# Gathers of a graph layer issued in two halves per tile by GpSimd

**Trace summary.** The page is one execution under the profiler, slowest core; times in us unless marked ns, Lnnn a source line. Parts: engine busy times, 40 slices in busy tenths (PEclk is TensorE's granted clock), DMA queues, the critical chain, the costliest instruction groups (busy, mean ns, idle before and its releaser), DMA issues.

```text
span 545.0 us, 14085 instructions
## 1 busy us (share of the span) xinstructions
PE 495.5 (91%) x4600; PEld 344.0 (63%) x4600; DVE 493.9 (91%) x1100; ACT 397.8 (73%) x762; POOL 306.4 (56%) x511
## 2 busy tenths in 40 slices
PE   3786999999989999899998999899998999989991
PEld 2444677667665677566775677567765677657761
DVE  3786999999999999999999999999999999998994
ACT  5843577569985888858985888867986699655854
POOL 2744563557645784457736674467826575557600
PEclk9988999999999999999999999999999999999996
DMA  7684444665737655666527654677477642022102
GB/s 255 186 216 88 130 103 127 158 149 115 135 100 185 155 137 125 143 181 132 145 67 200 152 140 101 142 184 167 107 111 199 148 109 60 4 69 55 43 2 78
DMA packets 84455, 69.52 MB, mean 128 GB/s; under 512 B 56291, under 2 KB 72934, under 8 KB 84326
## 3 DMA queue, kind: packets, MB, share of 16 engines
q1 hardware_dynamic: 77926, 54.93, 42.4%
q0 software_dynamic: 6400, 13.12, 9.5%
HBM read 50.99 MB, written 4.19 MB: 101 GB/s over the span
## 4 chain that ended last, share of the span: by engine, by line
PE 54%; DVE 22%; issue 8%; DVEq 7%; ACT 6%; DMA 1%; POOL 0%; SPq 0%; ACTq 0%; POOLq 0%
PE pair L1183 44%; DVE part L865 11%; DVEq L973 4%; PE p_V L1166 2%; DVE hot L860 2%; PE misc L1228 2%; PE misc L1229 2%; DMA adj_sb<-in_adj 1%; PE misc L1177 1%; PE misc L1230 1%; DVEq L1054 1%; DVE hot_high L860 1%; PE p_V L1223 1%; DVE agg_t L1015 1%; DVE g_feat L981 1%
## 5 line engine op out<-in xcount | busy, mean ns | idle before, releaser
L1183 PE MATMUL pair<-hot,x_part 128*128 128x128 bf16 (+3 forms) x3120 | 401.3, 276 | 10.6 <-DVE part L865 5.2
L1183 PEld LDWEIGHTS pair<-hot,x_part 128*128 128x128 bf16 x3120 | 237.0, 98 | 110.3 <-issue 13.4
L865 DVE TENSOR_REDUCE part<-pair 128x128 f32<-128x1024 f32 (+1 forms) x256 | 279.0, 1099 | 21.4 <-PE pair L1183 19.0
L508 POOL DMA_INDIRECT g_feat<-in_x,g_idx x200 | 197.3, 986 | 83.7 <-issue 72.5
L664 ACT ACTIVATE V<-p_V 128x512 bf16<-128x512 f32 x98 | 57.6, 588 | 59.4 <-PE p_V L1166 59.4
L589 POOL TENSOR_TENSOR y_sb<-relu_sb,x_sb 128x128 f32<-128x128 f32 x64 | 30.6, 479 | 123.4 <-ACT relu_sb L718 122.9
L692 ACT ACTIVATE hot<-V,first_bias 128x1024 bf16<-128x1024 bf16 x56 | 63.9, 1142 | 22.2 <-PE pair L1183 22.2
L860 DVE TENSOR_SCALAR hot<-V 128x1024 bf16<-128x1024 bf16 x224 | 77.2, 366 | 0.0
L707 ACT ACTIVATE hot<-distance,one 128x1024 bf16<-128x1024 bf16 x56 | 63.9, 1141 | 0.2
L657 ACT ACTIVATE mask<-adj_sb 128x1024 bf16<-128x1024 uint32 x56 | 58.7, 1049 | 7.3 <-DMA adj_sb<-in_adj 6.5
L700 ACT ACTIVATE distance<-V,second_bias 128x1024 bf16<-128x1024 bf16 x56 | 63.6, 1136 | 0.0
(11 more groups left out here) (107 smaller groups left out, 434.0 us busy)
## 6 DMA issues: line engine op xcount, KB each, us to landing
adj_sb<-in_adj SPq DMA_DIRECT2D x56, 512.0 KB
g_adj<-in_adj SPq DMA_DIRECT2D x8, 512.0 KB
x_sb<-in_x SPq DMA_DIRECT2D x8, 512.0 KB, 4.2
out<-y_sb SPq DMA_DIRECT2D x7, 512.0 KB, 5.2
g_feat<-in_x,g_idx POOLq DMA_INDIRECT x200
maskT<-mask SPq DMA_TRANSPOSE x49
out<-y_sb SPq DMA_DIRECT2D x1, 256.0 KB, 2.3
w_sb<-in_W SPq DMA_DIRECT2D x1, 128.0 KB, 6.3
```

Of the source, the lines that this page charges most:

```text
L508: pool.indirect_dma_start(out=g_feat[w][:, k, :], out_offset=None, in_=x_rows, in_offset=bass.IndirectOffsetOnAxis(ap=g_idx[w][:, k:k + 1] ...
L865: dve.tensor_reduce(part[:, par(q, s), :, p], slots_of(q, s, p).rearrange("f k i -> f i k"), AX.X, ALU.max).then_inc(s_used, 1)
L1183: last = pe.matmul(dst, x_part[:, q, part_no, kb], one_hot, start=(first and part_no == 0), stop=(final and part_no == PARTS - 1))
```

**Starting point.**

| | before |
|---|---|
| time, median of 3 runs | 547.15 us (546.97 to 548.14) |
| time of the profiled execution | 546.77 us |
| its span | 545.0 us |
| TensorE busy (PE) | 495.5 us, 91% |
| VectorE busy (DVE) | 493.9 us, 91% |
| ScalarE busy (ACT) | 397.8 us, 73% |
| GpSimd busy (POOL) | 306.4 us, 56% |
| of it the 200 gathers, L508 | 197.3 us, 986 ns each |
| mean granted TensorE clock | 0.985 |

**Reference program.**

```python
pri = -jnp.arange(N, dtype=jnp.float32)          # N = 1024
scores = jnp.where(A != 0, pri, neg_inf)
vals, idx = jax.lax.top_k(scores, 25)
valid = vals > neg_inf
feats = jax.vmap(lambda x, i: x[i])(X, idx)
feats = jnp.where(valid[..., None], feats, neg_inf)
agg = feats.max(axis=2)
degree = (A != 0).sum(axis=-1)
agg = jnp.where((degree <= 25)[..., None], jnp.maximum(agg, 0.0), agg)
h = jnp.concatenate([X, agg], axis=-1)
out = jax.nn.relu(jnp.einsum('bnf,fo->bno', h, W) + b)
x = _layernorm(x + out, axis=-1)
```

**Change tried.** Each step's gathers are issued in two parts: the first, with the larger half, where all were issued before; the second at the step's end, behind the residual and `redo`. The waits of step 1 stay ahead of the first part.

```diff
-            def gather0(i, q, s):
-                if s == 1:
+            def gather0(i, q, s, h):
+                if s == 1 and h == 0:
                     wait(s_idx0, 2 * i + q + 1)
                     if not is_first(i, q):
                         wait(s_g0max, 2 * i + q)
-                gather(0, phase_signal, range(GATHERS[s - 1], GATHERS[s]))
+                a, z = GATHERS[s - 1], GATHERS[s]
+                middle = (a + z + 1) // 2
+                gather(0, phase_signal, range(a, middle) if h == 0 else range(middle, z))
...
                 for s in range(1, NT):
                     if s < len(GATHERS):
-                        gather0(i, q, s)
+                        gather0(i, q, s, 0)
                     if s > 1:
...
                     redo(i, q, s)
+                    if s < len(GATHERS):
+                        gather0(i, q, s, 1)
                     if s == MT and not last:
                         index0(2 * i + q + 1, nq)
```

**Estimate beforehand.** The prediction took TensorE and VectorE to bound the kernel, with GpSimd off the chain. Its terms summed to 8 batches x 0 us, so it forecast 547.3 us, range 546.2 to 549.2.

**Effect.** Run time went up by 1.5%.

| | before | after |
|---|---|---|
| time, median of 10 runs | 547.10 us (546.66 to 548.14) | 555.51 us (551.07 to 557.85) |
| ratio after / before, 95% interval | | 1.0149 (1.0121 to 1.0176) |
| time and span of the profiled execution | 546.77, 545.0 us | 552.58, 550.8 us |
| VectorE busy | 493.9 us | 498.3 us |
| TensorE busy | 495.5 us | 497.1 us |

A forecast was written before the change was run, and what follows sets the result against it.

The forecast's parts named there:

- VectorE and TensorE bound the kernel, GpSimd is not on the chain: Chain that ended last: TensorE holds 54% of it, VectorE 22%, GpSimd none.
- Behind the branch of step 1 every gather takes the place of the one three numbers before: GpSimd's order in each batch: number 3 resumes instead of 6, so number 19 ends at 261.9 us.
- number 24's tail is two gathers longer: End of GpSimd's gathers in a batch: number 24 ends near 272.6 us instead of 270.1; VectorE reads it 3.0 us later.
- Both groups of rows land with over a microsecond left: Rows up to 19 and 24: VectorE reads 3.4 and 3.0 us after issue ends; a plain 64 KB transfer took 1.6 us.
- The remainders of x are made 2 us later, but ScalarE takes them later still: GpSimd's remainders of x: made near 266.7 us instead of 264.7, while ScalarE takes them only at 270.82.
- the sum is zero: Sum on the path over all batches: 8 batches x 0 us.
- The strongest way to slower, an uncovered branch: GpSimd's 1.85 us branch exposed in two further tiles per batch: number 24 2.3 us late, about 565 us; 17% with slow landings.
- Late landings, which shared the 17% with it: Gathered rows landing slowly, so VectorE waits: a way to slower, given 17% together with the exposed branch.

**Why the prediction was wrong.**

No change was predicted, 547.3 us with 74% for within 0.2%; the kernel became 1.5% slower, 555.5 us. The main cause is that the change moves GpSimd's work, above all a row of eight subtractions on 128x128 tiles, to a time at which it stops VectorE for up to 3.7 us. The second is that VectorE now waits for gathered rows. The subtractions cut to 4 of 128 columns took the loss from 1.49% to 0.46%, VectorE's readers put one group later took it to 0.91%, and both together to -0.06% (interval -0.16% to 0.04%). The two parts, about 5.6 and 3 us, make up the 8 us; the intervals leave each open by some 2 us. The kernel before gained nothing from the same cut of the subtractions (ratio 0.9996), so what it cures came with the change.

- *VectorE and TensorE bound the kernel, GpSimd is not on the chain.* Right for the kernel before, and it is why a stall of VectorE costs its full length: in the profiled execution VectorE's last reduction of gathered rows started 5.8 us later than before, and one stall, 3.3 us more than the same one-hot took before, and waits of 2.1 and 0.7 us make 6.1.
- *Behind the branch of step 1 every gather takes the place of the one three numbers before, and number 24's tail is two gathers longer.* Right in size. In the batch shown number 19 was to end at 261.9 us and number 24 at 272.6; less the 2.07 us by which the whole batch lies later, they ended at 261.9 and 272.8. But three gathers more, 3.7 us, lie ahead of number 24. They cost 2.7 us because GpSimd's 1.09 us of idle time before the residual were used up, and that idle time was what held the row of subtractions in its place. The harm comes from the split of step 1 alone: with step 1's six gathers issued together and the others split the kernel took 547.7 us (ratio 1.0003), with only step 1 split 555.1. In step 1 GpSimd waits for a ReLU before its second residual. In the batch shown it was idle there for 1.6 us before and for 6.3 us after, because three gathers no longer use that time and have to be issued behind it.
- *Both groups of rows land with over a microsecond left, as a transfer of the same size took 1.6 us.* This term was mis-sized. A plain store of 64 KB is no measure for a gather of 128 rows. In the kernel with the later readers and the short subtractions gathers landed 2.4 to 4.4 us after the start of their issue, median 3.0, the store 1.6 us after its own; and the estimate had added the 1.6 us to the end of the issue. In the changed kernel VectorE came for number 19 some 3.1 to 3.4 us after the issue's end in five batches. In two of them it had to wait until 4.0 and 4.1 us. In the last batch it came after 1.5 us and waited until 1.9, so there the margin was mis-sized and not the landing. With one wait for number 24 these are four waits of 0.4 to 0.8 us.
- *The remainders of x are made 2 us later, but ScalarE takes them later still; so the sum is zero.* This is the step that failed most. The order and the deadline were right: ScalarE took them at 272.82 us without a wait. But the step asked only who waits for the data, and not what runs beside the row while it runs. Before, the residual ahead of the row waited for ScalarE's ReLU, and that tied the row to a harmless place. Now it follows gather 19 at once, and a one-hot of VectorE that took 0.41 us before took 3.68 us, until the last subtraction ended. With only the first step split the row starts yet another gather later, and there five reductions of gathered rows took 1.9 to 3.1 us instead of 0.8.
- *The strongest way to slower, an uncovered branch.* It did not make the loss. With steps 2 to 5 split and the first whole, the branch was uncovered twice in the batch looked at, by 0.74 and 1.26 us, and the time stayed at 547.7 us. Late landings, which shared the 17% with it, did come true, for the smaller part of the loss. A stall of VectorE beside GpSimd was not among the ways named.

That the two engines exclude each other at a shared way into SBUF was not tested by itself; it is read from which instructions stretch. Those that stood still are bf16 one-hots from and to SBUF, or a reduction with two SBUF inputs; VectorE's reductions from PSUM beside the same rows in other batches took their usual 1.21 to 1.23 us. By the Trainium skill, page "SBUF — State Buffer", section "SBUF: two separate sides", VectorE and GpSimd share one port pair as an exclusive lock, which a VectorE instruction in a two-port mode or with two SBUF inputs needs, and "the other fully blocks". The trace agrees on the two-input reduction and on the PSUM one; that the one-hot runs in a two-port mode no run here shows. By that page the pair is held for one instruction; here VectorE stood through the residual and eight subtractions in a row, 3.5 us, and the measurement decides.

Left open is what lets VectorE in between two subtractions in one batch (0.41 us) and not in another (3.68 us). The place in the row alone does not decide it. With only step 1 split the five stretched reductions began 0.7 to 2.0 us after the start of the residual, and all were served only ahead of the eighth subtraction; before, the reduction beside the row began 0.5 to 0.9 us after it and took at most 1.08 us. Open is also how many stalls a usual execution holds. The profiled one, at 552.6 us, had one of 3.3 us extra, while cutting the subtractions short gained 5.6 us in the median. That executions of 557 us hold more such stalls fits the spread, which was 6.8 us, 4.1 us with VectorE's readers one group later, 2.8 us with the subtractions cut short and 2.3 us with both, but no profile of such an execution was taken.

**What to carry to other kernels.**

Before you move work on an engine that is off the chain, ask what will run beside it, not only who waits for its result: in this kernel a row of GpSimd instructions on SBUF held up VectorE for the length of the whole row. A wait ahead of such a row can be what keeps it in a harmless place, so look at what pins a start before you fill or empty an engine's idle time. Take the landing time of a gather from a trace that records it or from a reader that waited for one, and where there is none, allow for more than a contiguous transfer of its size takes.

**What the runs showed of the hardware.**

One VectorE instruction stood for 3.68 us behind nine GpSimd instructions of 0.4 to 0.5 us each, and was not served between them; in other batches it was served after one (0.44 us). A gather of 128 rows of 512 bytes landed 2.4 to 4.4 us after the start of its issue, median 3.0, where a plain 64 KB store took 1.6 us; at the latest a waiting VectorE started 4.1 us after the end of the issue. In the changed kernel GpSimd was idle for 1.64 to 2.17 us between the last residual of step 1 and the first gather behind the branch; where gathers and a residual ran ahead of the branch it was often idle for 0.16 us only.
